# Two blocks of a decoder kernel, projections and attention, become one block with one merged order of work

## What was changed

`phase_a` is gone as a block, and `phase_bc` is renamed `program`. The work of `phase_a` becomes words of `FIRST` (gx, gs, gv, gn, gt load, normalize and turn; gl, gw load and split a half weight; Q, R, H, Hs the q and k; V, Vs, Vo the v; G, Gs, Go the gate; dec, dp the decay), between the words of self-attention, which wait by semaphore for the stores of the rows that they read. The cross-attention buffers kst, the second v2, qst, p32, ph, pl, osb, o2 and oturned become views of one region `late`, on which the first words have wq, wk, wv, wg, the turned x, the weight stage and the q, k, v buffers. So the memsets of those buffers move to the words late and pad, and the first cross-attention step M0.0 waits for the last Q, V and G. The weight stage has 3 slots for 6, the context of batch 0 comes in eight pieces of 361 columns for four of 722. The gate is computed with Exp, Ln, Exp for Tanh, and the DMAs of the constants are issued by ScalarE for GpSimd. In `LAST` the words stand in another order, and the loss reduction on VectorE has its own word qr, where it was in qb. `FIRST` and `LAST` are whole new lists; `ORDER` is the same.

```diff
-def phase_a(nc, d, keep):
...
-    O14.0 O15.0
+    gx0.0 gs0.0 gx1.0 gl0.0 gv0.0 gn0.0 gl1.0 gn1.0 gs1.0 dec0.0 gv1.0 gw0.0 gc0.0 gl2.0 gt0.0 gl3.0 gt1.0 gx2.0
+    gx3.0 gn2.0 gw1.0 gn3.0 gt2.0 gw2.0 gt3.0 gw3.0 c0.0 Q0.0 gs2.0 gs3.0 Q1.0 gv2.0 gl4.0 R0.0 gn4.0 gl5.0 gl6.0
+    gw4.0 c1.0 gv3.0 gn5.0 c2.0 gl7.0 gt4.0 gw5.0 gt5.0 H0.0 Q2.0 gn6.0 V0.0 Hs0.0 gl8.0 R1.0 gw6.0 gt6.0 c3.0 gw7.0
+    c4.0 Vs0.0 Q3.0 gl9.0 H1.0 Hs1.0 gn7.0 G0.0 gw8.0 c5.0 gt7.0 G1.0 R2.0 R3.0 dp0.0 gl10.0 c6.0 pad0.0 Q4.0 Gs0.0
+    Q5.0 H2.0 Hs2.0 Gs1.0 Go0.0 c7.0 H3.0 gw9.0 dec2.0 R4.0 dec3.0 Vo0.0 k0.0 Go1.0 dec4.0 k1.0 G2.0 gw10.0 Hs3.0
+    H4.0 dp1.0 R5.0 sbias0.0 V1.0 Gs2.0 go0.0 Go2.0 sscore0.0 sbias1.0 Hs4.0 sbias2.0 sscore1.0 Q6.0 Vs1.0 smax0.0
+    sbias3.0 H5.0 sexp0.0 sscore2.0 sscore3.0 smax1.0 sexp1.0 smax2.0 smax3.0 gl11.0 Hs5.0 sexp2.0 R6.0 G3.0
+    strans0.0 strans1.0 Gs3.0 sbias0.1 Q7.0 c0.1 Go3.0 sout0.0 gl12.0 sout1.0 c1.1 sexp3.0 V2.0 R7.0 H6.0 strans2.0
+    gr0.0 Vs2.0 strans3.0 V3.0 Vo1.0 sbias1.1 sscore0.1 Vs3.0 gg0.0 sout2.0 sout3.0 smax0.1 G4.0 sbv.0 gw11.0
+    sscore1.1 Hs6.0 sexp0.1 smax1.1 sbias2.1 sscore2.1 ssum.0 Gs4.0 Vo2.0 V4.0 smean.0 sexp1.1 Vs4.0 sbias3.1
+    strans0.1 gl13.0 gl14.0 Vo3.0 Vo4.0 G5.0 H7.0 smax2.1 gw12.0 sdev.0 sscore3.1 strans1.1 Gs5.0 V5.0 svar.0 c2.1
...
+    strans2.1 gw15.0 k5.0 gl17.0 kst0.0 nturn.0 sexp3.1 sout2.1 gw16.0 nproj.0 gw17.0 c4.1 v0.0 v1.0 k6.0 pad1.0
+    v2.0 c5.1 M0.0 v3.0 strans3.1 sscore0.2 c6.1 M1.0 sscore1.2 sout3.1 M2.0 k7.0 c7.1 sbias2.2 sbv.1 sbias3.2 M3.0
+    v4.0 kst1.0 smax0.2 sexp0.2 ssum.1 X0.0 M4.0 v5.0 v0.1 W0.0 M5.0 strans0.2 S0.0 smean.1 S1.0 M6.0 sdev.1 k0.1
+    O0.0 c0.2 S2.0 svar.1 M7.0 O1.0 sscore2.2 snew.1 smax1.2 v1.1 X1.0 c1.2 M8.0 k1.1 sgate.1 S3.0 k2.1 c2.2 M9.0
+    W1.0 k3.1 sturn.1 O2.0 S4.0 O3.0 smax2.2 M10.0 c3.2 sout0.2 S5.0 sexp1.2 sproj.1 sexp2.2 k4.1 O4.0 sln.1 M11.0
...
-    dn.4 up.4 as.6 dn.5 base.7 as.7 dn.6 up.5 dn.7 up.6 up.7
+    smean.7 M0.6 sdev.7 M1.6 svar.7 M2.6 snew.7 xl.0 k0.7 M3.6 X0.6 v0.7 M4.6 W0.6 sgate.7 k1.7 M5.6 S0.6 sturn.7
+    S1.6 M6.6 k2.7 O0.6 xl.1 M7.6 tnorm0.5 X1.6 S2.6 sproj.7 M8.6 O1.6 S3.6 xl.2 sln.7 W1.6 k3.7 M9.6 O2.6 S4.6 O3.6
...
+NSTA = 3
...
-def phase_bc(nc, d, keep):
+def program(nc, d, keep):
...
+        late = sb("late", [P, 34208], F16)
+        kst = view(late, 0, (P, H, SP_), F16)
+        v2s0 = sb("v2", [P, KT * H * VW], F16)
+        v2 = [v2s0[:, :].rearrange("p (k h w) -> p k h w", h=H, w=VW), view(late, 24576, (P, KT, H, VW), F16)]
...
+        wa = {w: view(late, 8192 * i, (P, 2, C, E), F16) for i, w in enumerate(("wq", "wk", "wv", "wg"))}
+        wsplit = {**wa, **wb}
+        nT1 = view(late, 32768, (P, 2, C, TOK), F16)
+        astage = view(late, 45568, (P, NSTA, 2, E), F32)
+        qhl = view(late, 57856, (P, 2, 2, 2, NT), F16)
+        vbuf = view(late, 64256, (P, 2, H, VW), F16)
...
             def self_stacks(n):
+                for i in range(2):
+                    sp.wait_ge(a_qout[i], 16 * len(QK) // (2 if n < HALF else 1))
...
+                tiles_stored(sp, a_vout, n)
...
+                elif (task, arg) == ("late", 0):
+
+                    pool.wait_ge(a_qk, len(QK))
+                    pool.wait_ge(a_v, NTILE)
+                    pool.memset(kst[:, :, :].bitcast(F32), float(two_ms)).then_inc(s_init, 1)
+                    pool.wait_ge(s_init, 1)
+                    pool.memset(kst[0:96, :, S:SP_], 0.0).then_inc(s_init, 1)
+                elif (task, arg) == ("late", 1):
+
+                    pool.wait_ge(a_g, NTILE)
+                    pool.memset(v2[1][:, :, :, HD:HD + 1], WS).then_inc(s_init, 1)
+                    pool.memset(qst[:, :, :, :].bitcast(F32), 0.0).then_inc(s_init, 1)
...
+                    act.activation(s, ps[0:m, TURN_BANK["G", arg], :], ACT.Exp, scale=-1.0 / WS).then_inc(a_gsig, 1)
+                    act.wait_ge(a_gsig, 3 * arg + 1)
+                    act.activation(s, s, ACT.Ln, bias=1.0).then_inc(a_gsig, 1)
+                    act.wait_ge(a_gsig, 3 * arg + 2)
+                    act.activation(s, s, ACT.Exp, scale=-1.0).then_inc(a_gsig, 1)
...
+                elif (task, arg) == ("pad", 1):
+
+                    dve.wait_ge(a_wlo, NHALF)
+                    for i in range(2):
+                        dve.wait_ge(a_vout[i], 16 * ((NTILE + 1 - i) // 2))
+                        dve.wait_ge(a_qout[i], 16 * len(QK))
+                    dve.memset(ph[:, :, :, T:P], 0.0)
+                    dve.wait_ge(a_g, NTILE)
+                    dve.memset(wrow[:, :, :].bitcast(F32), 0.0)
+                    dve.memset(oturned[:, :, :, T:P], 0.0)
+                    dve.memset(pl[:, :, :, T:P], 0.0).then_inc(s_initd, 1)
...
-                elif task == "qb":
+                elif task == "qr":
                     dve.wait_ge(s_qsum, 3 * unit(arg, n) + 3)
                     dve.tensor_reduce(loss[:, arg, n * HALF:(n + 1) * HALF], sqs[:, 0].rearrange("p (b t) -> p b t", t=T),
                                       AX.X, ALU.add).then_inc(s_loss, 1)
...
+                        pe.wait_ge(s_initd, 5)
+
+                        pe.wait_ge(a_mul, len(QK))
+                        pe.wait_ge(a_vlo, NTILE)
+                        pe.wait_ge(a_gout, NTILE)
...
-            phase_a(nc, d, keep)
-            phase_bc(nc, d, keep)
+            program(nc, d, keep)
```

More of the change, by code:

```diff
@@ L492 @@
 STEPS = steps_of(FIRST, ORDER, LAST)
+ALLW = ("wq", "wk", "wv", "wg", "xWk", "xWv", "wo", "xWq", "xWo")
+NHALF = 2 * len(ALLW)
+NSTA = 3
+QK = [(w, j, hf) for hf in range(2) for w in range(2) for j in range(2)]
+NTILE = -(-TOK // P)
+ROWS_OF = [min(P, TOK - i * P) for i in range(NTILE)]
+TURNS = [s[:2] for s in STEPS if s[0] in ("gn", "V", "G")]
+TURN_BANK = {s: 6 + i % 2 for i, s in enumerate(TURNS)}
 def places(kinds, each):
@@ L589, in phase_bc @@
         rows = {r: rows4[0:T, i] for i, r in enumerate(("gamma", "beta", "bo", "bv"))}
-        rows.update({r: sb(r, [T, E], F32) for r in ("xbv", "xbo")})
         mean_w = sb("mean_w", [T, P], F32)
@@ L595, in phase_bc @@
         keys = sb("keys", [P, C, 2, S], F16)
[L596 to L600 removed]
+        late = sb("late", [P, 34208], F16)
+        kst = view(late, 0, (P, H, SP_), F16)
+        v2s0 = sb("v2", [P, KT * H * VW], F16)
+        v2 = [v2s0[:, :].rearrange("p (k h w) -> p k h w", h=H, w=VW), view(late, 24576, (P, KT, H, VW), F16)]
+        qst = view(late, 37056, (P, 2, H, P), F16)
         mx = sb("mx", [T, H], F32)
         wrow = sb("wrow", [T, GROUP, P], F16)
[L603 to L606 removed]
+        p32 = view(late, 45248, (P, 3, KT // 2, T), F32)
+        ph = view(late, 48848, (P, 2, KT, P), F16)
+        pl = view(late, 51920, (P, 2, KT, P), F16)
+        osb = view(late, 54992, (T, H, VW), F32)
+        rows.update({r: view(late, at, (T, E), F32) for r, at in (("xbv", 63248), ("xbo", 65296))})
         x1 = sb("x1", [T, 3, E], F32)
@@ L616, in phase_bc @@
         spl = view(own, 21920, (T, 2, GROUP, P), F16)
-        gate = sb("gate", [T, E], F32)
+        gate_s = sb("gate", [P, E], F32)
+        gate = gate_s[0:T]
         mx1 = sb("mx1", [T, H], F32)
@@ L630, in phase_bc @@
         q2 = sb("q2", [P, 2, C, T], F16)
-        o2 = sb("o2", [T, H, HD], F32)
+        o2 = view(late, 59152, (T, H, HD), F32)
         rec2 = sb("rec2", [T, H], F32)
-        oturned = sb("oturned", [P, 2, C, P], F16)
+        oturned = view(late, 61200, (P, 2, C, P), F16)
+        wa = {w: view(late, 8192 * i, (P, 2, C, E), F16) for i, w in enumerate(("wq", "wk", "wv", "wg"))}
[4 more added lines that the diff above has]
+        vbuf = view(late, 64256, (P, 2, H, VW), F16)
+        xWq0, xWo0 = (wb[w].rearrange("p a b c -> p (a b c)") for w in ("xWq", "xWo"))
+        qa, qb = view(xWq0, 0, (P, 2, NT), F32), view(xWq0, 3200, (P, 2, NT), F32)
+        rope = view(xWq0, 6400, (P, 4, T), F32)
+        gsig, gout = view(xWo0, 0, (P, 2, E), F32), view(xWo0, 4096, (P, 2, E), F32)
+        qrot = sb("qrot", [P, 2, 2, NT], F32)
+        bg, two_ones = wrow[0:HD + 1].rearrange("p h t -> p (h t)"), sb("two_ones", [HD + 1, P], F16)
+        bg32 = work[0:HD + 1, :]
+        xa = view(own, 0, (T, B, E), F32)
+        antok = view(own, 19872, (T, 2, E), F32)
+        abn, amv, aln = view(gate_s, 0, (T, B, 6), F32), view(gate_s, 192, (T, B, 2), F32), view(gate_s, 256, (T, 5, B), F32)
+        nmean, wdT = view(gate_s, 416, (P, C, B), F32), view(gate_s, 544, (P, C, H), F32)
+        adec, decx = view(gate_s, 800, (H, 4, B), F32), view(gate_s, 928, (H, B, H), F32)
+        dones, abd = view(gate_s, 1440, (H, P), F32), view(gate_s, 1952, (H, 1), F32)
         flat = lambda t: t.rearrange("p a b c -> p (a b c)")
@@ L661, in phase_bc @@
         bdn = view(qst0, 1152, (R, NAD, 1), F32)
-        k0 = kst.rearrange("p h t -> p (h t)")
+        k0 = view(late, 0, (P, H * SP_), F16)
         wd32 = [view(k0, 6144 * k, (P, C, R), F32) for k in range(NAD)]
@@ L760, in self_x @@
                 sp.dma_start(x1[:, n % 3], d["x"][n]).then_inc(s_self[4], 16)
```

(164 more changed lines are left out.)

586 lines of the change are left out of this document (192 added, 394 removed).

## The computation

```python
x = x + self_attention(layernorm(x))       # q, k with rope; gate = silu(n @ wg.T + bg); learned decay of the scores
x = x + cross_attention(layernorm(x), ctx) # ctx: 8 x 722 x 512; q from x, k and v from ctx
x = x + ffn(layernorm(x))                  # base product + one of 8 adapters per batch

# self_attention(n):
Q, K, V = proj(wq, bq), proj(wk, bk), proj(wv, bv); Q, K = rope(Q), rope(K)
pd = sigmoid(n.mean(axis=1) @ wd.T + bd); log_decay = log(1 - exp2(-5 - 8 * pd))
attn = softmax(Q @ K.T / scale + pos_diff * log_decay)
out = per_head_norm(attn @ V) * gamma + beta
return (silu(n @ wg.T + bg) * out) @ wo.T + bo
# ffn: for 8 experts relu(n @ W_enc) @ W_dec is compared with n; the expert with the least loss
# picks W_down and W_up:  n @ W_base + relu(n @ W_down) @ W_up
```

## Baseline

| | |
|---|---|
| median of 3 runs | 769.85 us (767.19 to 771.87) |
| the profiled execution | 771.1 us, span 769.3 us, mean granted TensorE clock 0.971 |
| busy, share of span | PE 682.4 us (89%), VectorE (DVE) 542.1 us (70%), ScalarE (ACT) 482.6 us (63%), GpSimd (POOL) 430.9 us (56%) |
| the first block | ends at about 103 us of the span |

### Its profile

How to read it: one execution, slowest core, us unless ns; L and a number is a source line. 1 busy time by engine, 2 the same in 40 slices (tenths; PEclk the granted TensorE clock), 3 DMA queues, 4 the chain that set the end, 5 groups by cost and what they waited for, 6 DMA issues and landing times.

```text
span 769.3 us, 17635 instructions
## 1 busy us (share of the span) xinstructions
PE 682.4 (89%) x6421; PEld 420.1 (55%) x6421; DVE 542.1 (70%) x1034; ACT 482.6 (63%) x1220; POOL 430.9 (56%) x489
## 2 busy tenths in 40 slices
PE   0899967788999999999999899999999888789986
PEld 0455424455666665675675576566556455445533
DVE  2898845557857865974883984785577797867664
ACT  2545534354785874874786587487367689956633
POOL 2014444413775864785686586577354559867830
PEclk9999987899999999999999999999999989999999
DMA  6447664364434443533533353413333430100103
GB/s 229 145 137 231 222 170 96 72 106 109 58 90 120 64 102 94 90 95 76 99 87 73 92 89 86 110 40 84 89 93 74 110 98 29 47 10 23 36 25 116
DMA packets 82032, 73.42 MB, mean 95 GB/s; under 512 B 45703, under 2 KB 70424, under 8 KB 81948
## 3 DMA queue, kind: packets, MB, share of 16 engines
q1 hardware_dynamic: 81564, 71.86, 37.6%
q0 software_dynamic: 240, 0.37, 0.2%
q10 hardware_dynamic: 144, 0.07, 0.0%
HBM read 42.83 MB, written 9.24 MB: 68 GB/s over the span
## 4 chain that ended last, share of the span: by engine, by line
PE 59%; DVE 10%; ACT 6%; POOL 5%; issue 4%; DMA 1%; SPq 1%; DVEq 0%; ACTq 0%; POOLq 0%
PE b_ps L408 45%; PE b_ps L1393 4%; PE b_ps L1375 3%; PE b_ps L1405 2%; POOL b_pl L856 2%; DVE b_mx L1107 2%; DVE b_keys L1094 2%; ACT b_keys L934 2%; PE b_ps L1407 1%; DVE b_v L1283 1%; DMA b_cst<-in_ctx 1%; DVE b_self L1150 1%; PE b_ps L1451 1%; PE b_ps L1428 1%; POOL b_keys L896 1%
## 5 line engine op out<-in xcount | busy, mean ns | idle before, releaser
L856 POOL TENSOR_TENSOR b_pl<-b_p,b_ph 128x300 f16<-128x300 f32 x256 | 192.9, 777 | 96.3 <-ACT b_ph L961 96.3
L408 PE MATMUL b_ps<-k_xWkv,k_ch 128*128 128x512 f16 (+1 forms) x576 | 134.8, 385 | 5.9 <-DVE b_self L1084 5.3
L408 PE MATMUL b_ps<-k_ch,k_xWkv 128*128 128x361 f16 x768 | 133.4, 327 | 0.7 <-DVE b_self L1150 0.2
L1107 DVE TENSOR_REDUCE b_mx<-b_ps 100x1 f32<-100x722 f32 x128 | 115.1, 899 | 1.6 <-PE b_ps L1375 1.5
L958 ACT ACTIVATE b_p<-b_ps 128x300 f32<-128x300 f32 x256 | 110.0, 430 | 9.3 <-PE b_ps L1393 8.9
L961 ACT ACTIVATE b_ph<-b_ps 128x300 f16<-128x300 f32 x256 | 112.5, 439 | 0.0
L408 PEld LDWEIGHTS b_ps<-k_ch,k_xWkv 128*128 128x128 f16 x768 | 74.9, 100 | 45.3 <-issue 2.6
L408 PEld LDWEIGHTS b_ps<-k_xWkv,k_ch 128*128 128x128 f16 (+1 forms) x576 | 56.6, 103 | 65.3 <-DVE b_self L1084 5.5
L1100 DVE TENSOR_TENSOR b_v<-b_ps,b_v 128x512 f16<-128x512 f32 (+1 forms) x48 | 33.1, 691 | 80.0 <-ACT b_v L943 79.8
L851 POOL TENSOR_TENSOR k_ch<-b_cst,k_ch 128x361 f16<-128x361 f32 x56 | 50.5, 903 | 67.1 <-ACT k_ch L928 67.1
L934 ACT ACTIVATE b_keys<-b_ps,cols 128x361 f16<-128x361 f32 x64 | 36.0, 563 | 80.9 <-PE b_ps L408 79.9
(11 more groups left out here) (269 smaller groups left out, 1406.4 us busy)
## 6 DMA issues: line engine op xcount, KB each, us to landing
b_kst<-b_keys SPq DMA_DIRECT2D x192, 90.2 KB, 2.2
b_cst<-in_ctx SPq DMA_DIRECT2D x56, 180.5 KB, 2.6
b_self<-q SPq DMA_DIRECT2D x24, 100.0 KB, 4.5
b_self<-k SPq DMA_DIRECT2D x24, 100.0 KB, 4.8
b_qst<-b_q SPq DMA_DIRECT2D x96, 25.0 KB, 1.9
b_self<-in_w_enc SPq DMA_DIRECT2D x4, 512.0 KB, 3.6
b_self<-in_w_dec SPq DMA_DIRECT2D x4, 512.0 KB, 3.5
b_self<-v SPq DMA_DIRECT2D x8, 203.1 KB
```

The costliest lines, as they stand in the source:

```text
L408: mm = pe.matmul(out, stationary(a, c), moving(b, c), start=(start and i == 0), stop=(stop and i == len(steps) - 1))
L856: pool.tensor_tensor(pl[:, arg % 2, half, 0:T], p32[:, (2 * H * n + 2 * arg + t) % 3], ph[:, arg % 2, half, 0:T], ALU.subtract).then_inc(s ...
L1107: dve.tensor_reduce(mx[:, arg:arg + 1], ps[0:T, MX:MX + 2, 0:SH], AX.XY, ALU.max).then_inc(mx_done, 1)
```

## Expected

TensorE was taken to bound the kernel, busy for 682.4 of 769.3 us. The terms summed as 13 + 6 + 3 - 3 - 1 = 18 us off 769.85, or about 752 us, between 736 and 766.

## Timing with the edit

New time over old: 0.9747, so faster.

The kernel after takes 751.77 us (749.92 to 753.12), the kernel before 769.57 us in the same comparison: a ratio of 0.9747, 95% interval [0.9725, 0.9768]; the two medians alone give 0.977. The profiled execution has a span of 751.3 us.

What follows compares the result with a forecast made beforehand.

Steps and rivals of the forecast that it cites:

- About 13 us of the 20 idle between 100 and 200 us recovered: Self-attention, 100 to 200 us: projections of q, k, v and gate fill TensorE's waits, recovering about 13 of 20.0 us idle.
- The barrier as a saving of its own: End of the first block: removing the barrier saves 5.33 us of waiting for memsets and 2.0 us of slow matmuls.
- The 7.98 us of a context piece: Old chain: the change takes the 7.98 us landing of a context piece out of it.
- About 6 us from the low clock: Between 100 and 200 us: about 6 us recovered of what TensorE's low granted clock costs.
- A start 3 us later: Start of kernel: Q comes first and needs four batches normalized where V needed two, so TensorE starts some 3 us later.
- 1 us for new waits: Merged stream: shared-region memsets stand in it and cross-attention waits for the last Q, V and G, costing 1 us.
- 3 us from the new last list: 600 to 700 us: new order and the loss reduction's own word recover perhaps 3 of 16.1 us idle.
- The rival: Merged list: memsets, stage slots and gate passes hold it up; spread gaps and low clock, 776 us; slower by over 0.5%: 0.06.

Runs made afterwards that it cites:

- The split kernel: Kernel after with FIRST split in two, first-block projections ahead of attention, but late memsets and last weights left among attention: 771.88 us, 1.0014 times the kernel before.
- Two cruder splits: Kernel after with FIRST split in two: all first-block words ahead of attention, 781.37 us; late memsets, last weights, rows and gate loads left among attention, 777.98 us.

## Afterwards

### Why the prediction was right, and where its terms were wrong

The forecast of 752 us (736 to 766) met the measured 751.8 us. Its main mechanism, projections that fill the waits of self-attention and hold the clock up, is what the runs showed. That the sum came out to the microsecond is luck: four of its five terms were off, by +2.1 and +4.5 us on one side and by 3.3 and 3 us on the other.

- **The cause.** The main cause of the gain is that the projections of q, k, v and the gate now stand between the steps of self-attention of the first two batches, where TensorE waited for VectorE and ScalarE. With the merged block, its buffers and its lists kept, and only this mixing undone, the kernel took 771.9 us (1.0014 times the kernel before, interval 0.9998 to 1.003); with it, 751.8 us. The difference is 20.1 us, or 18.3 us when each is set against the kernel before in its own comparison (771.4 and 769.6 us), and the whole gain is 17.8 us.
- **About 13 us of the 20 idle between 100 and 200 us recovered: right in size.** From 100 us to the first score of the second cross-attention batch, TensorE's idle time fell from 22.4 to 9.8 us, by 12.6 (between 100 and 200 us alone by 10.7).
- **The barrier as a saving of its own, 5.3 us of waiting and 2 us of slow matmuls: not seen, and not settled.** Of the 5.3 us only 2.3 were the wait for the memsets: TensorE stopped at 100.4 us, the other engines went on at 103.4 us, and the first matmul started at 105.7 us. The split kernel has no barrier, and gained nothing. Its self-attention of batch 0 began at 105.5 us for 119.4 us and waited in its own gaps: TensorE was idle for 17.2 us from 100 to 140 us (13.8 before), at a mean granted clock of 0.65 (0.75 before). But two of these waits, 7.8 us for 0.8 us before, stand where the list of the kernel before has products of the cross keys and the merged list has not, so a part of what the barrier cost may have been lost again to the order. A kernel without the barrier and with the old order was not run. Two cruder splits, each with one wait of about 10 us at the seam (for the last weight, for a load of bias rows), took 781.4 and 778.0 us. The 7.98 us of a context piece in the old chain were no saving of their own either: the chain of the split kernel from 105 to 134 us shows no DMA, and no time was gained.
- **About 6 us from the low clock: right in kind, 8.1 us of busy time in size.** TensorE was busy for 22.0 us at 1.2 GHz ahead of that score in the kernel before and for 6.8 us after. That the clock matters for the time was shown by itself: 62 matmuls without use (an estimated 13.2 us of work) in the gaps of the kernel before made it 5.2 us faster (765.6 us, ratio 0.9912, interval 0.9879 to 0.9945). The Trainium skill, "TensorE: Matmul & The Clock Gate", section Terms, puts the penalty at the throttled time times one minus the clock's ratio; by that page the 27.3 us of low stretches in the kernel before would cost an estimated 13.7 us. The traces put it lower, at 11.0 us, since TensorE was idle in 5.3 us of them.
- **A start 3 us later, since Q needs four batches where V needed two: wrong in sign.** The first projection product started at 23.3 us for 24.8, 1.4 us earlier. The named wait is there: TensorE waited for 3.4 us ahead of that product, until VectorE had split the turned fourth batch. What the prediction left out is that all began earlier: the first transpose started at 10.7 us for 17.8. Before, a word that scales the constants stood first in VectorE's list, and VectorE sat idle for 11.1 us until their loads had landed (12.6 us) ahead of the statistics of x. After, the statistics stand first and begin at 6.8 us. The order of words on an in-order engine outweighed the count of batches.
- **1 us for new waits: mis-sized, 4.3 us.** From the first projection product to 100 us TensorE was never idle before and for 4.3 us after. Not the memsets were the largest part, but the slot of the v buffer, whose store was issued at 88.0 us, 36 words behind the split that made it. ScalarE waited for it for 6.8 us, and TensorE behind it for 2.8 us in one piece. With that word moved up alone the kernel took 748.6 us. The Trainium skill, "DMA: Bandwidth & Descriptors", section Rules for kernel authors, advises issuing a DMA early and waiting for it late; this run agrees, with 3.1 us.
- **3 us from the new last list and its word for the loss reduction: wrong, nothing.** From the first score of the seventh batch to the end both lists take the same, 221.7 and 221.8 us, and the kernel before with the new list alone took 773.2 us, 2.4 us more. The list took 1.6 us of idle time away and gave it back as busy time: the half clock stood for 23.8 us of this part for 17.1 with the old list. The prediction counted the idle time and not the clock.
- **The rival, gaps that come back spread out with a low clock, 776 us,** did not happen in the kernel after. The split kernels showed such gaps, at 772 to 781 us, though for another reason: nothing stood in them. So the order of the merged list decides on which side the time ends.

The terms at that score are -12.6 for gaps, -8.1 for the clock, -1.5 for the start and +4.3 for new waits: -17.9 us, of 18.0 us between the two spans.

### What to carry to other kernels

When a phase of short dependent steps leaves the matmul engine in gaps, count them twice, as idle time and as the half clock behind them, and look for independent matmuls of a neighbouring phase to put between the steps. Removing the barrier between two phases makes that possible: here the kernel gained nothing with the barrier gone and the words unmixed, though with an order that was not made for it. Look at the clock beside the idle time when you judge an order: a list with 1.6 us less idle time took as long, since it stood at the half clock for longer. In a merged list, look for stores that free a buffer, and for words that wait for slow loads, since on an in-order engine one of them, a few dozen words out of place, holds up all behind it.

### What the runs showed of the hardware that was not expected

Matmuls whose results nobody reads made the kernel faster, by 5.2 us for an estimated 13.2 us of work (770.8 to 765.6 us). And the half clock can stand where TensorE is full: in the kernel after it was at 1.2 GHz from 103.4 to 106.8 us and busy for all 3.40 us of that, some microseconds behind the gap between 91 and 98 us. With that gap closed, by the earlier store, no low stretch lay there; but that kernel had two low stretches of 3.4 us as well, from 126.9 to 130.3 us and from 147.3 to 150.7 us. Another low stretch of the kernel after, from 134.1 to 137.5 us, was as full of work, and what set it off was not tried.
